# Attention and first routing of a hybrid block: order of the groups, and minima and routed rows on ScalarE

### What does this kernel compute?

```
x = x + attention(layernorm(x))                 # linear attention: q, k through elu + 1
x = x + ffn(layernorm(x))                       # top 2 of 8 experts, 1280 slots each
x = x + convolution(layernorm(x))               # dynamic convolution with softmaxed taps
x = x + ffn(layernorm(x))                       # the same experts again

q, k = elu(q) + 1, elu(k) + 1
out = (q @ sum_n(k v)) / (q @ sum_n(k) + 1e-6)  # per head
logits = layernorm(x) @ router.T                # top_k -> expert, position in its expert
buf.at[slot].set(rows[token])                   # kept if position < capacity
```

### Which lines change?

In the first part of the kernel (attention and first routing), four things change. ACT takes the two minima of a key group: it computes Relu(-x) and then Exp(-that) where DVE computed min(x, 0) and ACT its Exp. ACT writes the normalized rows of the router for the first routing too, from a scale and a shift that POOL computes, and one group ahead, at the end of the group before. The first group of batch 0 is routed after one key group of batch 1 instead of two, and the three others are woven into the next three groups. On POOL, a group's eight scatters are split into 4 + 3 + 1, with the roots of coming groups between them; the numbering of rows comes one group ahead, behind the scatters of the buffer's last user. The load of the first half of X is split into the first group and the rest.

```diff
-            return g + 2 if g + 2 < GPB else None
+            return g + 1 if g + 1 < GPB else None
...
-            eng.dma_start(X[:, 0:rt, :], x_v[:, 0:rt, :]).then_inc(s["x_in"], 16)
+            eng.dma_start(X[:, 0:GT, :], x_v[:, 0:GT, :]).then_inc(s["x_in"], 16)
+            eng.dma_start(X[:, GT:rt, :], x_v[:, GT:rt, :]).then_inc(s["x_rest"], 16)
...
@@ POOL
+                if norm == "r":
+                    eng.wait_ge(s["xf_ready"], grp(i, q, r) - 1)
...
-            rsqrt("r", grp(0, 0, 0))
-            rsqrt("a", grp(1, 2))
+            scale_shift("r", 0)
             for b in range(2):
                 split_weights(0, b, 0)
-            for g in ALL:
+            number_rows(0, 0, 0)
+            for g in range(NG + 1):
+                if g:
+                    scatter(*row(g - 1), 0, range(0, 4))
                 if g + 1 in ALL:
-                    rsqrt("r", grp(*row(g + 1), 0))
-                if g + 3 < GPB:
-                    rsqrt("a", grp(1, g + 3))
+                    scale_shift("r", g + 1)
+                if g:
+                    scatter(*row(g - 1), 0, range(4, 7))
+                if g + 2 < GPB:
+                    rsqrt("a", grp(1, g + 2))
+                if g:
+                    scatter(*row(g - 1), 0, range(7, 8))
+                if g + 1 in ALL:
+                    number_rows(*row(g + 1), 0)
                 if g < GPB:
                     add_bias(1, g)
-                number_rows(*row(g), 0)
-                scatter(*row(g), 0)
...
@@ ACT
+                    eng.activation(neg[:, :], bk[:, :], ACT.Relu, scale=-1.0).then_inc(s[negs], 1)
+                    eng.wait_ge(s[negs], grp(i, q))
+                    eng.wait_ge(s[done], grp(i, q) - 1)
+                    eng.activation(exp[:, :], neg[:, :], ACT.Exp, scale=-1.0).then_inc(s[exps], 1)
...
+            def route_rows(i, q, r):
+                eng.wait_ge(s["rstd_r"], grp(i, q, r))
+                if rows_moved(i, q - 2, r):
+                    eng.wait_ge(scattered[q % 2], rows_moved(i, q - 2, r))
+                eng.wait_ge(s["xfT_ready"], grp(i, q, r) - 2)
+                normed("r", xf[q % 2], lambda j: tile_of(X, i, q, j), "xf_ready")
+
+            route_rows(0, 0, 0)
...
                 if n:
                     copy_rows(1, n)
-                    copy_v(1, n)
                 gap_exp(*row(g), 0)
                 if n:
                     exps(1, n)
+                    copy_v(1, n)
+                if g + 1 in ALL:
+                    route_rows(*row(g + 1), 0)
                 if g + 2 in ALL:
                     copy_att(*row(g + 2))
...
@@ DVE
-                negatives(0, q)
...
+            attend(0, 0)
+            route_moments(chain, 0, 0, 0)
             normalize(chain, 0, 1)
-            attend(0, 0)
             phis(1, 0)
-            key_rows(1, 1)
-            route_moments(chain, 0, 0, 0)
-            key_moments(chain, 1, 2)
-            negatives(1, 1)
-            phis(1, 1)
             for g in ALL:
                 n = other(g)
-                route_rows(*row(g))
-                if g + 1 in ALL:
+                last_keys = n == GPB - 1
+                if g + 1 in ALL and g + 1 != GPB:
                     attend(*row(g + 1))
+                    route_moments(chain, *row(g + 1), 0)
                 if n:
                     key_rows(1, n)
-                if g + 1 in ALL:
+                choose(chain, *row(g), 0)
+                if g + 1 == GPB:
+                    attend(*row(g + 1))
                     route_moments(chain, *row(g + 1), 0)
-                choose(chain, *row(g), 0)
...
```

More of the change, by code:

```diff
@@ L216, in hybrid_block @@
         s = {n: sem(n) for n in (
-            "zero_rows", "zero_late", "x_in", "w_att", "w_conv", "consts_pool", "consts", "chain", "rooted",
+            "zero_rows", "zero_late", "x_in", "x_rest", "w_att", "w_conv", "consts_pool", "consts", "chain", "rooted",
             "var_a", "rstd_a", "xn_ready", "xnT_ready", "xnT_copied", "q_ready", "k_ready", "v_ready",
@@ L345, in _ @@
             for b in range(1, B):
-                eng.wait_ge(s["x_in"], 16 * b)
+                eng.wait_ge(s["x_rest"], 16 * b)
                 eng.dma_start(X[:, b * rt:(b + 1) * rt, :], x_v[:, b * rt:(b + 1) * rt, :])\
@@ L683, in exps @@
             def exps(i, q):
[L684 to L689, removed]
+                at_q, at_k, _ = key_banks(i, q)
+                for bk, ready, neg, negs, exp, done, exps in (
+                        (at_q, "q_ready", q_neg, "q_negs", q_exp, "q_done", "q_exps"),
+                        (at_k, "k_ready", k_neg, "k_negs", k_exp, "k_done", "k_exps")):
+                    eng.wait_ge(s[ready], grp(i, q))
+                    eng.wait_ge(s[exps], grp(i, q) - 1)
+                    eng.activation(neg[:, :], bk[:, :], ACT.Relu, scale=-1.0).then_inc(s[negs], 1)
+                    eng.wait_ge(s[negs], grp(i, q))
+                    eng.wait_ge(s[done], grp(i, q) - 1)
+                    eng.activation(exp[:, :], neg[:, :], ACT.Exp, scale=-1.0).then_inc(s[exps], 1)
             def copy_att(i, q):
@@ L747, in _, with normed @@
                 exps(0, q)
+            copy_att(0, 0)
             copy_rows(1, 0)
-            copy_att(0, 0)
+            exps(1, 0)
             copy_v(1, 0)
-            exps(1, 0)
             copy_att(0, 1)
-            copy_rows(1, 1)
-            copy_v(1, 1)
-            exps(1, 1)
+            def normed(norm, to, tile_at, ready):
+                for j in range(GT):
+                    ins = eng.activation(to[:, j, 0:C], tile_at(j), ACT.Identity, scale=rstd[norm][:, j:j + 1],
+                                         bias=shift[norm][:, j:j + 1])
+                ins.then_inc(s[ready], 1)
+            def route_rows(i, q, r):
[5 more added lines that the diff above has]
+            route_rows(0, 0, 0)
             def copy_twin(i, q, r):
@@ L803, in copy_inverse @@
                 eng.activation(z_inv[:, :], bank[7][:, :], ACT.Copy).then_inc(s["inv_copied"], 1)
[L805 to L809, removed]
             def z_rows(i, q):
@@ L818, in v_rows @@
                 normed("v", v_hat, lambda j: bank[6][:, C * j:C * (j + 1)], "v_normed")
[L820 to L825, removed]
             for g in range(-2, NG + 1):
@@ L836, in _ @@
                 if late:
-                    route_rows(*row(g - 1))
+                    route_rows(*row(g - 1), 1)
                 if next_:
@@ L926, in key_moments @@
                     eng.wait_ge(s["x_in"], 16 * (i + 1))
+                elif (i, q) == (0, 1):
+                    eng.wait_ge(s["x_rest"], 16)
                 moments(chain, "a", lambda j: tile_of(X, i, q, j), 1.0, LN_EPS)
@@ L932, in key_rows @@
                 center("a", xn[q % 2], lambda j: tile_of(X, i, q, j)).then_inc(s["xn_ready"], 1)
[L935 to L942, removed]
             def phis(i, q):
@@ L989, in route_moments @@
             def route_moments(chain, i, q, r):
+                eng.wait_ge(s["rstd_r"], grp(i, q, r) - 1)
                 moments(chain, "r", lambda j: tile_of(X, i, q, j), 1.0 + LN_EPS, LN_EPS * LN_EPS)
[L994 to L1001, removed]
             def choose(chain, i, q, r):
@@ L1122, in _ @@
             key_moments(chain, 1, 1)
-            negatives(1, 0)
+            attend(0, 0)
+            route_moments(chain, 0, 0, 0)
             normalize(chain, 0, 1)
-            attend(0, 0)
             phis(1, 0)
-            key_rows(1, 1)
-            route_moments(chain, 0, 0, 0)
-            key_moments(chain, 1, 2)
-            negatives(1, 1)
-            phis(1, 1)
             for g in ALL:
                 n = other(g)
-                route_rows(*row(g))
-                if g + 1 in ALL:
+                last_keys = n == GPB - 1
+                if g + 1 in ALL and g + 1 != GPB:
                     attend(*row(g + 1))
+                    route_moments(chain, *row(g + 1), 0)
                 if n:
                     key_rows(1, n)
-                if g + 1 in ALL:
+                choose(chain, *row(g), 0)
+                if g + 1 == GPB:
+                    attend(*row(g + 1))
                     route_moments(chain, *row(g + 1), 0)
-                choose(chain, *row(g), 0)
[L1142 to L1146, removed]
+                if n and n + 1 < GPB:
+                    key_moments(chain, 1, n + 1)
+                if g + 2 in ALL and not last_keys:
                     normalize(chain, *row(g + 2))
@@ L1150, in _ @@
                     phis(1, n)
-                if n == GPB - 1:
+                if last_keys:
                     states(1)
+                    normalize(chain, *row(g + 2))
             n0 += chain.n
@@ L1447, in _ @@
             query(0, 0)
+            turn_att(0, 0)
             turn_x(1, 0)
-            turn_att(0, 0)
+            project_att(0, 0)
+            query(0, 1)
             keys(1, 0)
-            query(0, 1)
-            project_att(0, 0)
             turn_att(0, 1)
```

(19 more changed lines are left out.)

### What did one profiled run look like?

How to read it: one execution, slowest core, us unless ns; L and a number is a source line. 1 busy time by engine, 2 the same in 40 slices (tenths; PEclk the granted TensorE clock), 3 DMA queues, 4 the chain that set the end, 5 groups by cost and what they waited for, 6 DMA issues and landing times. The chain is left out here.

```text
span 1025.3 us, 16470 instructions
## 1 busy us (share of the span) xinstructions
PE 802.8 (78%) x5648; PEld 651.7 (64%) x5648; DVE 640.6 (62%) x1543; ACT 311.0 (30%) x624; POOL 632.4 (62%) x507
## 2 busy tenths in 40 slices
PE   3767561599999993798887979788861499999993
PEld 3656451599999992453535546263431499999993
DVE  5677766367555542477989899888973145555441
ACT  2222110344444441313322322232221244444440
POOL 5246777268787775322476866567555468787774
PEclk9878555699999996889998989989875699999997
DMA  9994221244444535760725527072503245444434
GB/s 193 206 188 139 65 66 46 66 84 84 83 83 82 85 31 102 97 97 3 106 59 75 86 47 118 31 98 57 79 23 101 65 76 91 85 82 82 83 32 103
DMA packets 102260, 86.60 MB, mean 84 GB/s; under 512 B 8304, under 2 KB 85744, under 8 KB 102128
## 3 DMA queue, kind: packets, MB, share of 16 engines
q1 hardware_dynamic: 75056, 66.70, 33.1%
q0 software_dynamic: 27136, 19.02, 14.4%
HBM read 48.41 MB, written 39.39 MB: 86 GB/s over the span
## 5 line engine op out<-in xcount | busy, mean ns | idle before, releaser
L555 POOL DMA_INDIRECT resid<-yb,send_at x160 | 251.8, 1574 | 92.7 <-DVE yb L1075 48.8
L1390 PE MATMUL bank<-xbT_hi,w_lo 128*128 128x256 f32 x640 | 195.8, 306 | 5.3 <-DVE xbT_lo L1056 5.0
L1392 PE MATMUL bank<-xbT_hi,w_hi 128*128 128x256 f32 x640 | 182.3, 285 | 0.0
L1391 PE MATMUL bank<-xbT_lo,w_hi 128*128 128x256 f32 x640 | 182.2, 285 | 0.0
L1065 DVE TENSOR_TENSOR hid<-silu_g,bank 128x512 f32<-128x512 f32 x160 | 109.8, 686 | 94.0 <-PE bank L1392 66.2
L1193 DVE TENSOR_TENSOR arena_w<-taps,arena 128x2048 f32<-128x2048 f32 x64 | 155.6, 2433 | 15.1 <-PE bank L1535 8.4
L1415 PE MATMUL bank<-w_sb,hid 128*128 128x128 f32 x1280 | 155.6, 275 | 0.0
L1415 PEld LDWEIGHTS bank<-w_sb,hid 128*128 128x128 f32 x1280 | 149.8, 192 | 0.0
L725 ACT ACTIVATE silu_g<-bank 128x512 f32<-128x512 f32 x160 | 94.3, 589 | 178.2 <-PE bank L1392 178.0
L1390 PEld LDWEIGHTS bank<-xbT_hi,w_lo 128*128 128x128 f32 x640 | 123.4, 193 | 7.8 <-DVE xbT_lo L1056 5.8
L1391 PEld LDWEIGHTS bank<-xbT_lo,w_hi 128*128 128x128 f32 x640 | 124.1, 194 | 0.0
(11 more groups left out here) (173 smaller groups left out, 1281.5 us busy)
## 6 DMA issues: line engine op xcount, KB each, us to landing
taps<-ci_pad SPq DMA_DIRECT2D x56, 268.0 KB, 9.6
slots<-arena_w SPq DMA_DIRECT2D x16, 650.0 KB, 14.4
xb<-slots SPq DMA_DIRECT2D x16, 650.0 KB, 6.6
w_sb<-w12T SPq DMA_DIRECT2D x16, 512.0 KB, 4.0
w_sb<-w3T SPq DMA_DIRECT2D x16, 256.0 KB, 4.5
resid<-X SPq DMA_DIRECT2D x16, 256.0 KB, 2.3
resid<-yb,send_at POOLq DMA_INDIRECT x160, 3.3
taps<-ci_pad SPq DMA_DIRECT2D x8, 267.5 KB, 15.3
```

The lines of the kernel that those rows point to most:

```text
L555: eng.indirect_dma_start(resid[r], bass.IndirectOffsetOnAxis(send_at[b][:, t:t + 1], 0), yb[b][:, t, :], None, compute_op=ALU.add).then_in ...
L1390: eng.matmul(to, ws[1], xs[0], start=True, stop=False)
L1391: eng.matmul(to, ws[0], xs[1], start=False, stop=False)
L1392: return eng.matmul(to, ws[0], xs[0], start=False, stop=True)
```

### What were the times without the change?

| | us |
|---|---|
| runs | 1046.09, 1026.46, 1045.4 |
| median | 1045.4 |
| profiled execution, its time | 1027.06 |
| profiled execution, its span | 1025.3 |
| busy PE / DVE / POOL / ACT | 802.8 / 640.6 / 632.4 / 311.0 |
| indirect writes into `slots`, both passes, on POOL | 83.8 + 84.1 |
| indirect additions into `resid`, on POOL | 251.8 |

### What was predicted before the run?

POOL's queue of scatters was taken to bound the last five groups of the first routing. First scatter at 63 plus 117 for eight groups gave 180 us, some 4 us earlier, the rest untouched: 1024 us, range 1003 to 1044.

### What happened to the run time?

Run time went up by 1.7%.

The changed kernel is slower: median 1049.7 us of ten runs (1038.3 to 1059.0) against 1031.8 us of ten of the kernel before (1024.5 to 1046.1); the ratio of the two is 1.0166 with a 95% interval of 1.0106 to 1.0226. The forecast was 1024 us. The profiled execution took 1050.3 us (span 1048.6).

What follows compares the result with a forecast made beforehand.

Steps and rivals of the forecast that it cites:

- Group 0 routed earlier: First routing: group 0 routed before three key groups of batch 1 instead of two; first scatter at 63 instead of 82 us.
- A late group takes 14.6 us: POOL, first routing: 10.2 + 1.06 + 0.4 + 2.0 + 0.3 + 0.6 us, numbering waiting for the scatters' landing; 12.2 us before.
- 1.06 + 0.4 us: POOL time in a late group: 1.06 us for the root, about 0.4 for the multiplication for the shift.
- the 10.2: POOL, first routing: eight scatters back to back, put at about 10.2 us (138.18 to 148.19).
- Eight groups take 117 us: POOL, first routing: 16.9 + 2 x 15.9 + 4 x 14.6 + 10.2 = 117 us against 102 before; end at 180.
- 16.9 + 2 x 15.9: POOL, the first three groups: put at about 16 us each, for the bias and a root.
- The side that I had named for slower: Chain from landing over ACT's rows, PE, DVE to places exceeds POOL's period: groups 17.5 us, time 1047; slower overall 0.13.
- The rest is untouched: Everything after attention and first routing: claimed unchanged, with that stage ending some 4 us earlier.

### Why the prediction failed

The main cause of the measured outcome: the roots for the groups to come stand between the halves of a group's scatters on POOL, and so the second half waits for work that it does not need. With the roots put behind all eight scatters and nothing else changed, the last scatter ended at 179.2 us instead of 197.5, and the kernel took 1020 to 1033 us (four runs) where the changed one took 1038 to 1059 (ten). The 18.2 us come in two parts. Up to group 3's first scatter it is 11.2 us: 6.6 us were gained by the start of group 2, and 4.6 around one wait of 11.92 us that in the changed kernel stands in the middle of group 2's scatters, for the root of batch 1's first group. From there on it is 7.0 us, from a loop that holds three groups at 14.2 to 15.1 us where they then took 12.2 to 12.8.

Point by point:

- Group 0 routed earlier, its first scatter at 63 us instead of 82. Right in kind, too large: 71.25, a head start of 10.8 us and not 19; no sum stood behind the 63. I left out two things that the trace of after shows. The minima on ACT stand in series with the exponentials there, so the last sum of batch 0's keys ends at 38.1 us where it had ended at 36.8, although DVE has less to do. And group 0's choice, at 61.2, stands behind group 1's attention sum, which waited 4.3 us for PE.
- A late group takes 14.6 us, because numbering on POOL waits for the landing. The size was close, 15.0, by luck; the reason was wrong. With numbering moved to just ahead of its own scatters, where it waits for nothing, late groups still took 15.0 us: POOL stood 2.3 instead of 1.2 us in front of the root. What sets the 15.0 is the loop: scatters land, ACT writes the rows of the group two on into the freed buffer, PE turns them and then projects the next group, DVE adds it and takes its moments, POOL takes the root, and only then issues the last four scatters. The step that failed is the reading of the split itself: I charged the root 1.06 + 0.4 us of POOL's time, and no wait. With the root behind the scatters the same way leads to the scatters of the group after, with twice the time for it, and no late root waits. Only this tie of the loop was undone in a run; PE's new order, the turn ahead of the projection, is another tie, and what undoing that would give was not measured. (The eight scatters in the rows take 10.0 us, 138.18 to 148.17; the 10.2 includes the gap behind the last.)
- Not foreseen, and the largest single wait: the root of group 4, the first of batch 1, between the scatters of group 2. It needs batch 1's last keys, state, first query, normalization and projection, and on DVE also group 3's choice. It cost POOL 11.92 us with four ready scatters behind it.
- Eight groups take 117 us, and so the last scatter ends at 180. They took 126.2, from 71.25 to 197.45, and the two errors inside have opposite signs. From group 0's first scatter to group 3's it was 61.8 us instead of 48.7 (16.9 + 2 x 15.9), with the 11.92 us wait in it. From there to group 7's it was 54.5 instead of 58.4, since group 6, whose scatters no root splits, took 10.2. With the 8.3 us of the start the last scatter came 17.4 us later than forecast.
- The side that I had named for slower, a chain from landing over ACT, PE and DVE longer than POOL's own period, is the one that came, but not as I had it: it ends at a root, not at the places, and runs at 15.0 us a group and not 17.5; the 11.92 us wait came on top of it. That its 1047 us lie near the 1049.7 measured is luck: of the difference between the two profiled executions, 11.2 us are the convolution stage's. I gave it little weight without following what each half of the scatters waits for.
- The rest is untouched. That is shown up to the experts' first addition, which moved by the same 13.4 us as the last scatter. The convolution stage, with the same code, took 11.2 us longer in the profiled execution; why stays open.

The landing, 2.3 us from issue in the median, agrees with what the Trainium skill says in "DMA: Bandwidth & Descriptors", section "Anatomy of one DMA — SWDGE (gpsimd) path": about 2 us of a transfer's time are fixed, and most of that is completion. In this trace 1.4 of the 2.3 us come after POOL's own 0.97. What matters here is where it stands: behind a root and a shift of about 1.3 us, with all roots behind the scatters, it cost POOL nothing, and in a loop with ACT, PE and DVE it counts in every group.

In the kernel before, batch 1's first attention sum came at 112.6 us and its scatters were due at 138, so that no group waited for it. The change makes group 0 early and batch 1's keys late (the last key group is woven into the third group instead of the second), so the head start ran into batch 1. With the roots behind all scatters the sum came at 114.3; with group 3's turn, router and choice also put ahead of batch 1's first query, it came at 111.6 and the last scatter ended at 174.5, 9.5 us earlier than before: the head start is then nearly all there. That is one execution's trace (1033.9 us, 344.0 of them in the convolution stage), so that the kernel as a whole gains by it is not shown.

### What carries over to other kernels?

An operation that waits must not be put between pieces of work that are ready: on an engine with one queue, splitting a batch to let something through makes the rest of the batch depend on it. Before moving an operation, follow what it waits for over all engines; if the way leads back to the batch it splits, the loop's length can become the new period. When some groups are pulled ahead, look at the first group that depends on what was pushed back.

### What did the runs show of the hardware?

- The convolution stage, the same instructions each time, took 325.6, 336.8, 325.9, 336.8 and 344.0 us in the profiled executions of the five kernels. What sets the level stays open.
- A scatter of 128 rows holds POOL for 0.97 us, with 0.30 between two. What an interruption adds depends on the operation: after root and shift 0.54 us pass until the next scatter starts, after a root alone 0.19 (the changed kernel, at 83.03 us), less than between two scatters.
- POOL's longest wait for a landing fell where most was moved: behind group 0's last scatter POOL of the changed kernel waited 3.82 us, until 87.88, and from 84 to 88 us the core moved 256 GB/s; behind the later groups it waited 1.39 to 1.42 us, at 20 to 54 GB/s. That the traffic is the cause was not tested. The longest wait ends 4.85 us after the last of those scatters starts, where the view of landings has 3.5 at most for this kernel; the two do not agree, and why is open.
- Four row tiles scaled and shifted took ACT 1.65 us, and DVE, in the kernel before, 1.11 to 1.12 for the same work in five of the eight groups (2.18 at worst).
